# Two buffers for the rounded weight pieces, and the pieces made two steps later in a layer

## The chip, the cores and the metric

The kernel runs on one core of a Trainium2 chip. A core has five instruction streams that run side by side and meet only through semaphores: PE (TensorE, matrix products), DVE (VectorE), ACT (ScalarE), POOL (GpSimd) and SP (SyncE, which here only issues DMAs). The metric is the device time of one execution in microseconds. Before the change three runs gave 2940.89, 2938.77 and 2939.37 us, with a median of 2939.37 us. The profiled execution took 2940.01 us, and 2938.2 us lie between its first and its last instruction.

## The reference, cut to what matters

There are 64 sequences of 64 tokens with 128 features. A cross-attention layer comes first, and then six layers of local attention with a feed-forward part. The change touches only how the six matrices `Wqkv` (128 x 3072) are prepared. They are used here:

```python
for i in range(DEPTH):                                   # DEPTH = 6
    x = attn_layer(shift_tokens(x), Wqkv[i], q_scale[i], k_scale[i], Wo[i]) + x
    x = ffn_layer(shift_tokens(x), ln_g[i], ln_b[i], W1[i], b1[i], W2[i], b2[i]) + x

def attn_layer(x, Wqkv, qs, ksc, Wo):
    qkv = x @ Wqkv                                       # 16 heads of 64, for q, k and v
    ...                                                  # l2norm, rotary, softmax in windows of 32
    return out @ Wo
```

## The kernel before, in words

**Split products.** The product `x @ Wqkv` is done with rounded operands (type fp32r). Each weight is split into a rounded part `w_hi` and the rest `w_lo`, each input likewise into `xs_hi` and `xs_lo`, and three products are summed (`project`, L714 to L716). `Wqkv` is cut by columns into six pieces of 512.

**Pieces.** While layer L runs, the weights of layer L + 1 lie raw in `w_raw` and are split piece by piece. For piece i ACT rounds the 128 x 512 piece into `w_cut` (`cut_hi_at`, L1124). SP copies `w_cut` to memory outside the core (`w_parts[0, i]`, L353). POOL subtracts `w_cut` from the raw piece in place, which leaves the rest (`cut_lo_at`, L516). SP copies the rest out too (`w_parts[1, i]`, L355). When the last tile of layer L has used a piece of `w_hi` and `w_lo`, SP loads the new piece over it (`get_parts`, L364 and L365). There is one buffer `w_cut`. So the next rounding waits until the copy of the piece before has landed (`hi_put`) and until POOL has made the rest of the piece before (`lo_cut`).

**Steps.** A layer is 16 steps, q = 0 to 15, and each step feeds a quad of four sequences (256 tokens) into a software pipeline. In its step k, PE projects quad k and does the transposes, the scores and most of the attention of quad k - 1; ACT and POOL run the same quads one step later in their own numbering. The order of the work on each engine is written out by hand in a function `step` for each engine, and an engine takes its instructions strictly in that order. The pieces are made in steps `FIRST_CUT` to `FIRST_CUT + 5` of layers 0 to 4, thirty in all; layer 5 has none.

**What stands beside the pieces.** In ACT's step the rounding stands between `ffn_rstd` (L1230) and `exponent(k - 3, 1)` (L1175), the exponential of a softmax. In POOL's step the subtraction stands ahead of `normalise(k - 2, 1)` (L507), the scaling of the same softmax, and of a `rotary_sum` (L489). The semaphores of that softmax run from ACT's exponential to DVE's `row_sum` (L1598) and `row_inverse` (L1607), then to POOL's `normalise`, to PE's transposes of the probabilities (L823), to ACT's `evacuate_pt` (L1184), and to PE's `values` (L841), which begins with a tiny product at L576 that carries the wait.

**SP.** Its queue runs in one order for each layer: `put_parts` (twelve copies out), the load of the next raw weights (L384), `get_parts` (twelve loads), and `next_layer`, whose last DMA (L376) waits for the last feed-forward product of the old layer, which PE does in step 3 of the new one.

Of the kernel before, what the change touches and what calls it, by code (L numbers as in the profile page):

```python
# [7 lines left out]
F32 = mybir.dt.float32  # L8
F32R = mybir.dt.float32r
BF16 = mybir.dt.bfloat16  # L10
I32 = mybir.dt.int32
ALU = mybir.AluOpType
# [8 lines left out]
NQUAD = NTILE // 2  # L21
# [11 lines left out]
WCOL = [0, INNER, 512, INNER + 512, 2 * INNER, 2 * INNER + 512]  # L33
UNITS = 8
NEWTON = 9
FIRST_CUT = 4
PAIRS = DEPTH * NQUAD
TILES = DEPTH * NTILE

# [30 lines left out]
def transformer_program(nc, x, ctx_in, wgate, bgate, outnorm, wqkv, qscale, kscale, wo, w1, w2, vec,  # L70
                        rot_c, band_c, causal_c, out):
    with ExitStack() as stack:
        def sb(name, shape, dt=F32):
            return stack.enter_context(nc.sbuf_tensor(name, shape, dt))
# [4 lines left out]
        def sem(name):  # L79
            return stack.enter_context(nc.semaphore(name))  # L80
# [40 lines left out]
        w_raw = sb("w_raw", [128, 3 * INNER])  # L121
        w_hi = sb("w_hi", [128, 3 * INNER], F32R)
        w_lo = sb("w_lo", [128, 3 * INNER], F32R)
        w_cut = sb("w_cut", [128, 512], F32R)
        w_parts = nc.dram_tensor("w_parts", (2, 6, 128, 512), F32, kind="Internal").ap()
        wo_s = sb("wo_s", [128, 8, 128])
        w1_raw = sb("w1_raw", [128, 2 * FF])
# [104 lines left out]
        resid, xs_half, xs_ready, fx_ready, fn_step, h_ready, ffn_done = map(  # L232
            sem, ("resid", "xs_half", "xs_ready", "fx_ready", "fn_step", "h_ready", "ffn_done"))
        wlo_done, tabs_ready, vec_ready = sem("wlo_done"), sem("tabs_ready"), sem("vec_ready")
        hi_cut, lo_cut, hi_put, lo_put = sem("hi_cut"), sem("lo_cut"), sem("hi_put"), sem("lo_put")
        w_in = [sem(f"w_in{u}") for u in range(6)]
        ld_bias, bias_mm, gain_ready, w1_ready = sem("ld_bias"), sem("bias_mm"), sem("gain_ready"), sem("w1_ready")
        add_done, rv_done, pn_ready, xlo_half = sem("add_done"), sem("rv_done"), sem("pn_ready"), sem("xlo_half")
# [16 lines left out]
        def g3(ap, n):  # L255

            return ap.rearrange("p (a n) -> p a n", n=n)
# [48 lines left out]
        def later(L):  # L306

            return L > 0
# [12 lines left out]
        @block.sync  # L321
        def _(sp):
            xv = x.rearrange("(p t) d -> t p d", t=TOK)
            cv = ctx_in.rearrange("(p t) d -> t p d", t=TOK)
            for k, (first, end) in enumerate(PIECES):
                sl = slice(first * 512, end * 512)
                sp.dma_start(g3(xtok[:, sl], D), xv[:, 4 * first:4 * end, :]).then_inc(ld_x[k], 16)
                sp.dma_start(g3(ctok[:, sl], D), cv[:, 4 * first:4 * end, :]).then_inc(ld_ctx[k], 16)
                if k == 0:
                    sp.dma_start(wg[:], wgate.rearrange("(k p) g -> p k g", p=128)).then_inc(ld_gate, 16)  # L330
                    sp.dma_start(bg[:], bgate.partition_broadcast(128)).then_inc(ld_gate, 16)
            sp.dma_start(onorm[:], outnorm.partition_broadcast(128)).then_inc(ld_small, 16)
            sp.dma_start(causal[:], causal_c).then_inc(ld_small, 16)
            sp.dma_start(vecs_all[:], vec).then_inc(ld_vec, 16)
            sp.dma_start(w1_raw[:], w1[0]).then_inc(ld_w1, 16)
            for layer in range(1, DEPTH):
                sp.dma_start(w1_all[layer], w1[layer]).then_inc(ld_bias, 16)
            sp.dma_start(rot_base[:], rot_c).then_inc(ld_tab, 16)
            sp.dma_start(band_f[:], band_c).then_inc(ld_tab, 16)
            for k, src in enumerate((qscale, kscale)):  # L340
                rep = src.partition_broadcast(128)
                sp.dma_start(scales[:, :, k, :], rep).then_inc(ld_tab, 16)
            sp.dma_start(w_raw[:], wqkv[0]).then_inc(ld_wqkv, 16)
            sp.dma_start(wo_s[:], wo[0]).then_inc(ld_wo, 16)
            sp.dma_start(w2_s[:], w2[0]).then_inc(ld_w2, 16)
            def put_parts(L):

                for i in range(6):
                    sl = slice(WCOL[i], WCOL[i] + 512)
                    sp.wait_ge(hi_cut, 6 * L + i + 1)  # L350
                    if L > 0:
                        sp.wait_ge(w_in[i], 32 * L)
                    sp.dma_start(w_parts[0, i], w_cut[:].bitcast(F32)).then_inc(hi_put, 16)  # L353
                    sp.wait_ge(lo_cut, 6 * L + i + 1)
                    sp.dma_start(w_parts[1, i], w_raw[:, sl]).then_inc(lo_put, 16)  # L355
                sp.wait_ge(hi_put, 96 * L + 96)
                sp.wait_ge(lo_put, 96 * L + 96)

            def get_parts(L):

                for u in range(6):
                    sl = slice(WCOL[u], WCOL[u] + 512)
                    sp.wait_ge(qkv_mm, 6 * NTILE * L + 6 * NTILE - 5 + u)
                    sp.dma_start(w_hi[:, sl].bitcast(F32), w_parts[0, u]).then_inc(w_in[u], 16)  # L364
                    sp.dma_start(w_lo[:, sl].bitcast(F32), w_parts[1, u]).then_inc(w_in[u], 16)  # L365

            def next_layer(L):

                sp.wait_ge(wo_mm, NQUAD * L + NQUAD)
                sp.dma_start(wo_s[:], wo[L + 1]).then_inc(ld_wo, 16)  # L370

                sp.wait_ge(vec_ready, L + 1)
                sp.wait_ge(w1_ready, L + 1)
                sp.dma_start(w1_raw[:], w1[L + 1]).then_inc(ld_w1, 16)
                sp.wait_ge(w2_mm, NQUAD * L + NQUAD)
                sp.dma_start(w2_s[:], w2[L + 1]).then_inc(ld_w2, 16)  # L376

            sp.wait_ge(whi_done, 6)
            sp.wait_ge(wlo_done, 6)
            sp.dma_start(w_raw[:], wqkv[1]).then_inc(ld_wqkv, 16)  # L380
            for L in range(DEPTH - 1):
                put_parts(L)
                if L < DEPTH - 2:
                    sp.dma_start(w_raw[:], wqkv[L + 2]).then_inc(ld_wqkv, 16)  # L384
                get_parts(L)
                next_layer(L)
            ov = out.rearrange("(p t) d -> t p d", t=TOK)
            for k in range(UNITS):

                sp.wait_ge(end_add, k + 1)  # L390
                sp.dma_start(ov[:, 4 * k:4 * k + 4, :], g3(xtok[:, k * 512:(k + 1) * 512], D)).then_inc(stored, 16)
            sp.wait_ge(stored, 16 * UNITS)
# [3 lines left out]
        def _(pool):  # L396
            gps = nc.gpsimd
# [112 lines left out]
            def cut_lo_at(q, L, cut):  # L510

                if cut and FIRST_CUT <= q < FIRST_CUT + 6:
                    i = q - FIRST_CUT
                    sl = slice(WCOL[i], WCOL[i] + 512)
                    pool.wait_ge(hi_cut, 6 * L + i + 1)
                    gps.tensor_tensor(w_raw[:, sl], w_raw[:, sl], w_cut[:].bitcast(F32), ALU.subtract).then_inc(lo_cut, 1)  # L516

            def step(k, q, L, cut=False):

                stationary_lo(k - 1, 0, local(q, 1))  # L520
                rotary_sum(k - 2, 1, 2)
                scale_qk(k - 2, 0, 0)
                scale_qk(k - 2, 0, 1)
                scale_qk(k - 2, 0, 2)
                scale_qk(k - 2, 0, 3)
                scale_qk(k - 2, 1, 0)
                scale_qk(k - 2, 1, 1)
                rotary_sum(k - 2, 1, 3)
                scale_qk(k - 2, 1, 2)
                scale_qk(k - 2, 1, 3)  # L530
                stationary_lo(k - 1, 1, local(q, 1))
                rotary_sum(k - 1, 0, 0)
                rotary_sum(k - 1, 0, 1)
                rotary_sum(k - 1, 0, 2)
                normalise(k - 2, 0)
                rotary_sum(k - 1, 0, 3)
                rotary_sum(k - 1, 1, 0)
                cut_lo_at(q, L, cut)
                normalise(k - 2, 1)
                rotary_sum(k - 1, 1, 1)  # L540
# [18 lines left out]
            for u in range(1, 4):  # L559
                rotary_sum(0, 0, u, hoisted=True)  # L560
            for L in range(DEPTH):
                for q in range(10):
                    step(NQUAD * L + q, q, L, L < DEPTH - 1)
                for q in range(10, NQUAD):
                    step(NQUAD * L + q, q, L)
            for q in range(2):
                step(PAIRS + q, NQUAD + q, DEPTH)
# [397 lines left out]
        def _(act):  # L965
# [148 lines left out]
            def cut_hi_at(q, L, cut):  # L1114

                if cut and FIRST_CUT <= q < FIRST_CUT + 6:
                    i = q - FIRST_CUT
                    sl = slice(WCOL[i], WCOL[i] + 512)
                    if i == 0:
                        act.wait_ge(ld_wqkv, 16 * L + 32)  # L1120
                    if i > 0 or later(L):
                        act.wait_ge(hi_put, 96 * L + 16 * i)
                        act.wait_ge(lo_cut, 6 * L + i)
                    nc.scalar.copy(w_cut[:], w_raw[:, sl]).then_inc(hi_cut, 1)  # L1124

            def stationary_hi(p, a, j, settled, hoisted=False):

# [190 lines left out]
                    scale_w1(0)  # L1318
            act.wait_ge(x1_kept, UNITS)
            for L in range(DEPTH):  # L1320
                for q in range(10):
                    step(NQUAD * L + q, q, L, L < DEPTH - 1)
                for q in range(10, NQUAD):
                    step(NQUAD * L + q, q, L)
            for q in range(5):
                step(PAIRS + q, NQUAD + q, DEPTH)
# [440 lines left out]
```

## Time and profile before

| what | before |
|---|---|
| median of three runs | 2939.37 us |
| profiled execution | 2940.01 us |
| its span, first to last instruction | 2938.2 us |
| PE busy | 2803.2 us (95%) |
| DVE busy | 2619.1 us (89%) |
| POOL busy | 2366.9 us (81%) |
| ACT busy | 2281.2 us (78%) |
| mean granted clock of PE | 0.983 |

The profile is of one execution. The share of busy time is an average over the whole span, and steps with and without a piece differ. So the trace is read by steps: a row of a step that has a piece beside a row of a step that has none. An instruction that repeats in each step, at the same place in its engine's order, serves as a mark, and the distance of two marks is the length of a step.

### The profile page before, as it was taken

What the parts mean: (1) busy time and instruction counts of PE and PEld (TensorE: products, weight loads), DVE (VectorE), ACT (ScalarE), POOL (GpSimd) and SP (SyncE); (2) the same over time, 40 slices, a digit from 0 to 9 for tenths busy, and PEclk for the clock granted to TensorE, in tenths of its full rate; (3) what the DMA queues carried; (4) which work ended last, traced back from release to release, by engine and by line L of the source; (5) the groups of instructions that cost most, each with busy time, mean ns of one, the idle gap of its engine ahead of it and who ended that gap; (6) DMA issues with size and microseconds to landing.
All of it is one profiled execution on the core that took longest, in us unless ns stands there. A gap on an engine that the chain in (4) does not pass through costs nothing.

```text
span 2938.2 us, 98320 instructions
## 1 busy us (share of the span) xinstructions
PE 2803.2 (95%) x39235; PEld 2290.8 (78%) x39235; DVE 2619.1 (89%) x3947; ACT 2281.2 (78%) x4224; POOL 2366.9 (81%) x2215
## 2 busy tenths in 40 slices
PE   7788999998999999999999899999899999999997
PEld 4667788887778887778888778888777888888886
DVE  4688899998899998889999789999889999999995
ACT  3566788887878887788887788888777888888885
POOL 3787888887888887888888788888788888888883
PEclk9899999999999999999999999999999999999999
DMA  4000000100000010010010000010000001000001
GB/s 128 25 5 23 17 27 2 45 14 23 16 34 2 2 57 16 16 41 2 2 45 14 30 16 27 2 45 14 22 16 13 2 2 57 5 2 2 2 2 30
DMA packets 37318, 62.36 MB, mean 21 GB/s; under 512 B 5248, under 2 KB 18560, under 8 KB 36096
## 3 DMA queue, kind: packets, MB, share of 16 engines
q1 hardware_dynamic: 36864, 56.06, 5.7%
q8 instruction: 315, 5.16, 0.8%
q14 instruction: 139, 1.14, 0.1%
HBM read 38.23 MB, written 17.83 MB: 19 GB/s over the span
## 4 chain that ended last, share of the span: by engine, by line
PE 72%; POOL 11%; issue 10%; ACT 4%; DVE 3%; DMA 1%; POOLq 0%; SPq 0%; ACTq 0%; DVEq 0%
PE o L854 9%; POOL arena L489 6%; PE o L841 6%; PE s L810 5%; PE o L793 5%; PE s L823 5%; PE p L883 4%; PE p L793 4%; PE p L714 4%; PE p L715 4%; PE p L716 4%; PE p L896 3%; POOL arena L498 2%; PE s L883 2%; PE o L716 2%
## 5 line engine op out<-in xcount | busy, mean ns | idle before, releaser
L489 POOL TENSOR_TENSOR arena<-arena 128x512 f32<-128x512 f32 x768 | 974.9, 1286 | 18.4 <-DVE arena L1515 2.2
L498 POOL TENSOR_TENSOR arena<-arena,rinv 128x512 f32<-128x512 f32 x768 | 778.6, 1046 | 204.2 <-DVE rinv L1566 204.2
L507 POOL TENSOR_TENSOR es<-es,sinv 128x1024 f32<-128x1024 f32 x192 | 365.4, 1903 | 219.6 <-DVE sinv L1607 219.6
L1502 DVE TENSOR_REDUCE ss<-sq 128x8 f32<-128x512 f32 x768 | 498.9, 670 | 4.9 <-ACT sq L1147 4.7
L1175 ACT ACTIVATE es<-es 128x1024 f32<-128x1024 f32 x192 | 203.3, 1059 | 199.7 <-DVE es L1590 194.7
L854 PE MATMUL o<-oT,wo_s 128*128 128x256 f32 x1536 | 357.1, 385 | 0.0
L1515 DVE TENSOR_TENSOR arena<-p,tabs 128x1024 f32<-128x1024 f32 x288 | 350.1, 1216 | 3.5 <-ACT sq L1147 3.5
L1515 DVE TENSOR_TENSOR arena<-o,tabs 128x1024 f32<-128x1024 f32 x288 | 350.4, 1217 | 0.1
L1598 DVE TENSOR_REDUCE ssum<-es 128x16 f32<-128x1024 f32 x192 | 233.4, 1216 | 101.6 <-ACT es L1175 101.5
L854 PEld LDWEIGHTS o<-oT,wo_s 128*128 128x128 f32 x1536 | 284.0, 190 | 41.2
L714 PE MATMUL p<-w_hi,xs_hi 128*128 128x512 f32 x576 | 292.2, 507 | 4.5 <-DVE xT L1646 3.4
L1581 DVE TENSOR_REDUCE smax<-s 128x16 f32<-128x1024 f32 x192 | 229.2, 1194 | 56.6 <-PE s L810 56.6
L1184 ACT COPY pT<-s 128x1024 f32<-128x1024 f32 x192 | 194.3, 1012 | 70.4 <-PE s L823 63.3
L1515 DVE TENSOR_TENSOR arena<-t,tabs 128x1024 f32<-128x1024 f32 x192 | 233.3, 1215 | 7.3 <-ACT sq L1147 7.3
L793 PE MATMUL o<-ident,arena 128*128 128x128 f32 x1536 | 236.4, 277 | 2.8 <-DVE arena L1515 2.3
L793 PEld LDWEIGHTS p<-ident,arena 128*128 128x128 f32 x1536 | 191.4, 141 | 58.9 <-issue 3.8
L793 PE MATMUL p<-ident,arena 128*128 128x128 f32 x1536 | 231.5, 273 | 4.6 <-DVE arena L1515 3.3
L1590 DVE TENSOR_TENSOR es<-s,smax 128x1024 f32<-128x1024 f32 x192 | 232.6, 1212 | 0.2
L841 PE MATMUL o<-pT,vt 64*64 64x64 f32 x12288 | 230.9, 226 | 0.0
L715 PE MATMUL p<-w_lo,xs_hi 128*128 128x512 f32 x576 | 230.8, 401 | 0.0
L810 PEld LDWEIGHTS s<-kT,qT 64*64 64x64 f32 x12288 | 196.6, 134 | 43.4 <-issue 43.4
L716 PE MATMUL p<-w_hi,xs_lo 128*128 128x512 f32 x576 | 228.7, 397 | 0.0
(239 smaller groups left out, 6905.4 us busy)
## 6 DMA issues: line engine op xcount, KB each, us to landing
w_raw<-in_wqkv SPq DMA_DIRECT2D x6, 1536.0 KB, 6.7
w_parts<-w_cut SPq DMA_DIRECT2D x30, 256.0 KB, 2.0
w_parts<-w_raw SPq DMA_DIRECT2D x30, 256.0 KB, 2.1
w_hi<-w_parts SPq DMA_DIRECT2D x30, 256.0 KB, 3.0
w_lo<-w_parts SPq DMA_DIRECT2D x30, 256.0 KB, 3.9
wo_s<-in_wo SPq DMA_DIRECT2D x6, 512.0 KB, 3.7
out_x<-xtok SPq DMA_DIRECT2D x8, 256.0 KB, 2.8
w_raw<-in_w SPq DMA_DIRECT2D x6, 341.0 KB, 4.1
```

What stands on the lines that cost most here:

```text
L489: gps.tensor_tensor(total, cosine, sine[:, :, ::-1, :], ALU.add).then_inc(add_done, 1)
L498: gps.tensor_tensor(g3(ad[:, c, :], DH), g3(ad[:, c, :], DH), bc(rinv[:, 8 * c:8 * c + 8], DH), ALU.mult).then_inc(rv_done, 1)
L507: gps.tensor_tensor(g3(es[:, a, :], S), g3(es[:, a, :], S), bc(sinv[:, a, :], S), ALU.mult).then_inc(pn_ready, 1)
L714: mm(bk[:], xh, wh, start=True, stop=False)
L715: mm(bk[:], xh, wl, start=False, stop=False)
L716: mm(bk[:], xl, wh, start=False, stop=True).then_inc(qkv_mm, 1)
L793: last = nc.tensor.transpose(bk[:, k * 128:(k + 1) * 128], ad[:, 4 * a + u, k * 128:(k + 1) * 128], ident[:])
L810: last = mm(SC[h][HALVES[x], c:c + 64], qT[HALVES[h], a, K, s * 64:s * 64 + 64], kT[HALVES[h], a, K, s * 64:s * 64 + 64], start=False, sto ...
L841: last = mm(OT[s][HALVES[h], K * 64:K * 64 + 64], vt[HALVES[s], a, hd * DH:(hd + 1) * DH], pT[HALVES[s], a, c:c + 64], start=True, stop=True)
L854: last = mm(WOB[:, 0:256], wo_s[:, k, :], oT[:, k, :], start=(k == 0), stop=(k == 7))
L1502: v.tensor_reduce(ss[:, 8 * c:8 * c + 8], g3(sq[:, u, :], DH), AX_X, ALU.add).then_inc(ss_red, 1)
L1515: tt(both, twice, table, ALU.mult).then_inc(rope_done, 1)
```

## The change

There are two buffers, `w_cut[0]` and `w_cut[1]`, and piece i uses number i % 2. There are two semaphores, `hi_put[0]` and `hi_put[1]`, which count the copies out of each buffer. The rounding of piece i waits for the copy and the subtraction of piece i - 2 (before: i - 1). `FIRST_CUT` goes from 4 to 6, so the pieces are made in steps 6 to 11.

```diff
-FIRST_CUT = 4
+FIRST_CUT = 6
-        w_cut = sb("w_cut", [128, 512], F32R)
+        w_cut = [sb(f"w_cut{k}", [128, 512], F32R) for k in range(2)]
-        hi_cut, lo_cut, hi_put, lo_put = sem("hi_cut"), sem("lo_cut"), sem("hi_put"), sem("lo_put")
+        hi_cut, lo_cut, lo_put = sem("hi_cut"), sem("lo_cut"), sem("lo_put")
+        hi_put = [sem(f"hi_put{k}") for k in range(2)]
 # SP, put_parts
-                    sp.dma_start(w_parts[0, i], w_cut[:].bitcast(F32)).then_inc(hi_put, 16)
+                    sp.dma_start(w_parts[0, i], w_cut[i % 2][:].bitcast(F32)).then_inc(hi_put[i % 2], 16)
...
-                sp.wait_ge(hi_put, 96 * L + 96)
+                for k in range(2):
+                    sp.wait_ge(hi_put[k], 48 * L + 48)
 # POOL, cut_lo_at
-                    gps.tensor_tensor(w_raw[:, sl], w_raw[:, sl], w_cut[:].bitcast(F32), ALU.subtract).then_inc(lo_cut, 1)
+                    gps.tensor_tensor(w_raw[:, sl], w_raw[:, sl], w_cut[i % 2][:].bitcast(F32), ALU.subtract).then_inc(lo_cut, 1)
 # ACT, cut_hi_at
-                    if i > 0 or later(L):
-                        act.wait_ge(hi_put, 96 * L + 16 * i)
-                        act.wait_ge(lo_cut, 6 * L + i)
-                    nc.scalar.copy(w_cut[:], w_raw[:, sl]).then_inc(hi_cut, 1)
+                    if i > 1 or later(L):
+                        act.wait_ge(hi_put[i % 2], 48 * L + 16 * (i // 2))
+                        act.wait_ge(lo_cut, 6 * L + i - 1)
+                    nc.scalar.copy(w_cut[i % 2][:], w_raw[:, sl]).then_inc(hi_cut, 1)
 # POOL and ACT, the loops over the steps of a layer
-                for q in range(10):
+                for q in range(12):
                     step(NQUAD * L + q, q, L, L < DEPTH - 1)
-                for q in range(10, NQUAD):
+                for q in range(12, NQUAD):
                     step(NQUAD * L + q, q, L)
```

ACT's order in step 4 of layer 1 before, from the end of `stationary_hi` to `evacuate_pt`; the names are out<-in, and the brackets hold the semaphores that are waited for:

```order
L1138 CAST xs_hi<-xT 64x2x63
L1230 ACTIVATE frs<-fln 128x256 [waits fn_step,fln_done]
L1124 CAST w_cut<-w_raw 128x512 [waits lo_cut,hi_put,ld_wqkv]
L1175 ACTIVATE es<-es 128x1024 [waits s_sub]
L1184 COPY pT<-s 128x1024 [waits pv_mm,pt_mm]
```

ACT's order now in step 6 of layer 1, over the same stretch (the lines of the file are two further down):

```order
L1140 CAST xs_hi<-xT 64x2x63
L1232 ACTIVATE frs<-fln 128x256 [waits fn_step,fln_done]
L1126 CAST w_cut<-w_raw 128x512 [waits lo_cut,hi_put0,ld_wqkv]
L1177 ACTIVATE es<-es 128x1024 [waits s_sub]
L1186 COPY pT<-s 128x1024 [waits pv_mm,pt_mm]
```

The rounding stands at the same place of a step, two steps later, and waits on the count of one of two buffers. Steps 4 and 5 go from `ffn_rstd` straight to the exponential.

POOL's order in step 4 of layer 1 before, around the subtraction:

```order
L507 TENSOR_TENSOR es<-es,sinv 128x1024 [waits e_inv]
L489 TENSOR_TENSOR arena<-arena 128x512 [waits t_mm,rope_done] x2
L516 TENSOR_TENSOR w_raw<-w_raw,w_cut 128x512 [waits hi_cut]
L507 TENSOR_TENSOR es<-es,sinv 128x1024 [waits e_inv]
L489 TENSOR_TENSOR arena<-arena 128x512 [waits t_mm,rope_done]
L475 TENSOR_TENSOR xs_lo<-xT,xs_hi 64x128 [waits qkv_mm,xs_half]
```

POOL's order now in step 6 of layer 1, over the same stretch:

```order
L509 TENSOR_TENSOR es<-es,sinv 128x1024 [waits e_inv]
L491 TENSOR_TENSOR arena<-arena 128x512 [waits t_mm,rope_done] x2
L518 TENSOR_TENSOR w_raw<-w_raw,w_cut 128x512 [waits hi_cut]
L509 TENSOR_TENSOR es<-es,sinv 128x1024 [waits e_inv]
L491 TENSOR_TENSOR arena<-arena 128x512 [waits t_mm,rope_done]
L477 TENSOR_TENSOR xs_lo<-xT,xs_hi 64x128 [waits qkv_mm,xs_half]
```

The subtraction too keeps its place in a step, with the same wait, and moves by two steps. PE's and DVE's orders stay as they were, and SP's DMAs keep theirs.

## Rows read from the trace of the kernel before

**Rows 1.** The page: span, and the chain that ended last, by engine.
```profile
span 2938.2 us, 98320 instructions
PE 72%; POOL 11%; issue 10%; ACT 4%; DVE 3%; DMA 1%; POOLq 0%; SPq 0%; ACTq 0%; DVEq 0%
```

**Rows 2.** All that touches w_cut: durations min/median/max; ACT's idle time before the rounding.
```profile
L1124 ACT CAST w_cut<-w_raw x30: 601/617/619, 194.4 to 2208.5; 128x512 fp32r<-128x512 f32 x30
L516 POOL TENSOR_TENSOR w_raw<-w_raw,w_cut x30: 1266/1272/1287, 226.0 to 2237.8; 128x512 f32<-128x512 f32 x30
  POOL w_raw L516: 124.9, 21
  DMA w_parts<-w_cut: 38.0, 4
```

**Rows 3.** Windows between POOL's subtractions in layer 1, then three windows of 27.62 us.
```profile
core 0: us, PE busy (x) PEld busy (x) DVE busy (x) ACT busy (x) POOL busy (x), PEclk, DMA share, GB/s
685.79:721.69 35.90, 30.04 (x385) 24.93 (x384) 27.16 (x40) 23.46 (x43) 24.79 (x25) 0.90 0.08 29
721.69:753.20 31.51, 29.31 (x386) 24.11 (x385) 26.45 (x39) 23.46 (x43) 24.79 (x25) 0.95 0.05 19
753.20:783.86 30.66, 28.05 (x386) 22.77 (x385) 26.54 (x39) 23.47 (x43) 24.76 (x24) 1.00 0.05 19
...
845.16:872.78 27.62, 27.62 (x386) 22.86 (x385) 26.42 (x40) 22.95 (x43) 24.78 (x24) 1.00 0.19 69
...
900.40:928.02 27.62, 27.62 (x386) 22.85 (x385) 26.43 (x40) 22.95 (x43) 23.53 (x23) 1.00 0.01 2
```

**Rows 4.** Timeline of POOL (start, duration, idle before): scaling in steps without pieces.
```profile
873.86 1.90 POOL L507 TENSOR_TENSOR es<-es,sinv 128x1024 f32<-128x1024 f32 x1 [1.03 <-DVE sinv L1607]
...
901.48 1.90 POOL L507 TENSOR_TENSOR es<-es,sinv 128x1024 f32<-128x1024 f32 x1 [1.03 <-DVE sinv L1607]
```

**Rows 5.** Timeline of PE after the longest stall of layer 1.
```profile
693.33 0.16 PE L576 MATMUL o<-identb 128*128 128x1 bf16 x1 [5.86 <-ACT pT L1184]
...
695.93 0.63 PE L715 MATMUL p<-w_lo,xs_hi 128*128 128x512 f32 x1
...
714.88 0.40 PE L715 MATMUL o<-w_lo,xs_hi 128*128 128x512 f32 x1
```

**Rows 6.** Timeline of ACT around a rounding of layer 1, and a step later without one.
```profile
815.87 0.62 ACT L1124 CAST w_cut<-w_raw 128x512 fp32r<-128x512 f32 x1 [5.93 <-POOL w_raw L516]
816.39 1.05 ACT L1175 ACTIVATE es<-es 128x1024 f32<-128x1024 f32 x1
...
843.32 1.06 ACT L1175 ACTIVATE es<-es 128x1024 f32<-128x1024 f32 x1 [2.73 <-DVE es L1590]
```

**Rows 7.** Timeline of SP's DMA issues in layer 1.
```profile
687.50 0.33 SPq L376 DMA_DIRECT2D w_s<-in_w  x1
...
848.59 0.33 SPq L384 DMA_DIRECT2D w_raw<-in_wqkv  x1
1031.68 0.32 SPq L364 DMA_DIRECT2D w_hi<-w_parts  x1
```

**Rows 8.** Timeline of POOL: first and last subtraction of layers 0 and 4.
```profile
225.95 1.27 POOL L516 TENSOR_TENSOR w_raw<-w_raw,w_cut 128x512 f32<-128x512 f32 x1
...
380.95 1.27 POOL L516 TENSOR_TENSOR w_raw<-w_raw,w_cut 128x512 f32<-128x512 f32 x1
...
2078.37 1.27 POOL L516 TENSOR_TENSOR w_raw<-w_raw,w_cut 128x512 f32<-128x512 f32 x1
...
2237.76 1.29 POOL L516 TENSOR_TENSOR w_raw<-w_raw,w_cut 128x512 f32<-128x512 f32 x1
```

**Rows 9.** Timeline of POOL: the scaling right after layer 1's last subtraction.
```profile
846.39 1.91 POOL L507 TENSOR_TENSOR es<-es,sinv 128x1024 f32<-128x1024 f32 x1
```

**Rows 10.** Timeline of DVE beside layer 1's last subtraction, which runs from 845.16.
```profile
844.66 1.21 DVE L1598 TENSOR_REDUCE ssum<-es 128x16 f32<-128x1024 f32 x1
845.91 0.25 DVE L1607 RECIPROCAL sinv<-ssum 128x16 f32<-128x16 f32 x1
```

More of the change, by code:

```diff
@@ L1320, in _ @@
             for L in range(DEPTH):
-                for q in range(10):
+                for q in range(12):
                     step(NQUAD * L + q, q, L, L < DEPTH - 1)
-                for q in range(10, NQUAD):
+                for q in range(12, NQUAD):
                     step(NQUAD * L + q, q, L)
```

## The prediction

> **What bounds the kernel now.** I read the chain of waits first. It gives PE 72% of the span and POOL 11% [rows 1], so PE sets the end for most of the time, and the question is where PE stands still. Then I asked for everything that touches `w_cut`. Before 25 of its 30 roundings ACT sat idle, 124.9 us for POOL's subtraction (21 times) and 38.0 us for the copy out (4 times) [rows 2]. Idle time of ACT costs nothing by itself. What it costs PE is read from windows, cut at POOL's subtractions, so that each window is one step of layer 1 [rows 3].
>
> A step without pieces takes 27.62 us: the marks stand at 873.86 and 901.48 [rows 4]. PE is busy for 27.62 of 27.62 us there, so such a step runs at PE's own pace (last of [rows 3]). The windows that hold a wait of ACT are longer: 35.90, 31.51 and three of about 30.66 us (one of the three is shown). PE is idle in them for 35.90 - 30.04 = 5.86 us, for 2.20 us and for 2.61 us. In the first two PE is also slower at work: it needs 30.04 and 29.31 us for what takes 27.62, at a granted clock of 0.90 and 0.95 against 1.00. A matmul of L715 that takes 0.40 us at full pace took 0.63 us just after the 5.86 us stall [rows 5].
>
> The mechanism is a loop between ACT and POOL. ACT reached a rounding at 815.87 - 5.93 = 809.94 us, and waited until POOL had subtracted the piece before [rows 6]. Behind the rounding on ACT stands the exponential of the softmax. DVE's sum, POOL's scaling, PE's transposes and ACT's evacuation all follow from that one exponential, and PE's `values` waits at L576 for the last of them [rows 5]. In a step without a rounding ACT waits at that place anyway, 2.73 us, for DVE's subtraction [rows 6]. So ACT is late by about 5.93 + 0.62 - 2.73 = 3.8 us, and PE loses 2.6 us of it, the rest being its lead.
>
> The first gap of a layer is longer because SP stands in `next_layer`. The last DMA of that goes out at 687.50 us [rows 7], and only then can SP copy out the first piece, which was rounded long before. ACT waits for that copy, 38.0 / 4 = 9.5 us each time [rows 2].
>
> **The change, part by part.**
>
> *Two buffers.* Piece i now waits for the subtraction and the copy of piece i - 2. ACT reaches a rounding about 5.9 us before POOL is done with the piece before. The subtraction of piece i - 2 was done a step earlier, so 27.62 - 5.9 = 21.7 us before ACT asks. The copy of piece i - 2 stands in SP's queue behind the copy of the rest of piece i - 3, which waits for that subtraction; that is one more step back. Both waits are over when ACT comes to them, so I take their new cost at zero.
>
> What goes is the whole excess of the steps with a wait. Each layer has six pieces and five gaps between them, and the windows after the last subtraction are at 27.62 us again, so the excess lies between the first and the last subtraction.
> - Layer 1: from 685.79 to 845.16 is 159.37 us [rows 3]. Less 5 x 27.62 = 138.10, that is 21.27 us.
> - Layer 4: 2237.76 - 2078.37 = 159.39 us [rows 8], so 21.29 us. Layers 2 and 3 repeat the pattern, and I take 21.27 us for each.
> - Layer 0: 380.95 - 225.95 = 155.00 us [rows 8], so 16.90 us. It has no `next_layer` ahead of it, hence no wait for the copy.
> - Sum: 16.90 + 4 x 21.27 = 102.0 us.
>
> *Steps 6 to 11.* Two buffers alone would already serve the waits on the subtraction. The copy of the first piece would still be late when it is rounded in step 4, but only the third piece would ask for it, a step after it has landed. By step 6 SP has left `next_layer` by more than a step. I give the move nothing of its own. What it issues later: the twelve copies out go two steps later, and so does the load of the next raw weights, now at 848.59 us. SP then sits until 1031.68 us, when the old layer's last tile is done [rows 7]. That margin of 183.1 us falls by two steps to 183.1 - 55.2 = 127.9 us, still more than four steps. ACT and POOL lose a rounding and a subtraction in steps 4 and 5 and get them in 10 and 11, which ran at 27.62 us.
>
> *What stays.* Thirty roundings of 0.617 us and thirty subtractions of 1.272 us [rows 2] are still done. The rounding lies inside the 2.73 us in which ACT waits for DVE. The subtraction stands ahead of a scaling that waits 1.03 us for DVE in a step without one [rows 4]; 1.27 us does not fit into that by about 0.24 us. One subtraction of each layer already runs with no wait of ACT behind it, the last. There the scaling began at 846.39 us [rows 9]; a step earlier than the mark at 873.86 would be 846.24. So it slipped by 0.15 us, and that window still took 27.62 us with PE busy throughout (the window from 845.16 in [rows 3]). The bounds are therefore zero, by that row, and 30 x (1.27 + 0.62) = 56.7 us if neither were hidden. I take zero, since the row shows the very case; no gain below zero is left, as PE has no idle time in such a step.
>
> A rule of the Trainium skill speaks against that zero. The row first: the thirty subtractions took 1266 to 1287 ns [rows 2], and beside the last one DVE ran a sum and a reciprocal, each with one input [rows 10]. "SBUF — State Buffer", section "Who interferes with whom", says that a VectorE instruction with two SBUF inputs and a GpSimd one that reads SBUF shut each other out for the whole instruction. In the longer steps DVE stood idle for part of the time beside the subtraction, so the rule might only now begin to bite. By the rule at its worst the sum would be 102.0 - 30 x 1.27 = 63.9 us, by the row 102.0 us. The spread of 21 ns shows no subtraction that was shut out, and DVE's order beside it stays as it is.
>
> Sum against the profiled execution: 2940.01 - 102.0 = 2838.0 us. It is 0.6 us above the median of 2939.37 us, so the median should come to 2837.4 us.
>
> **The rivals.**
> - *The subtraction is not hidden.* Six in a row, each with a rounding in the same step, might add up where a single one did not. For it: the overhang of 0.24 us, and that each of the other subtractions was followed by a stall, which gave POOL time. Against it: with the subtraction POOL is busy 24.78 of 27.62 us (the window from 845.16 in [rows 3]), so it has 2.84 us in each step to make a slip good. At full price 30 x 1.27 = 38.1 us are lost: 2875.5 us.
> - *Only the wait for the copy goes.* If ACT's late exponential had another cause than the wait in front of it, the gaps of 30.66 and 31.51 us would stay, and only the surplus of the first gap would go: 4 x (35.90 - 31.51) = 17.6 us, so 2921.8 us. Against it: the exponential starts right behind the rounding, and the step that has no wait has no excess.
> - *Weights late at the end of a layer, slower than before.* SP's copies end two steps later, and the loads of the next layer's pieces stand behind them in the same queue. If the copies or the raw load were to outlast the margin of 127.9 us, PE would stand at the opening of five layers. It is slower than before once each opening waits over 102.0 / 5 = 20.4 us; a whole step each time costs 5 x 27.62 = 138 us, so 2837.4 + 138 = 2975 us. Against it: the raw load goes out 3.4 us after the last subtraction began, and nothing in SP's queue between is new.
> - *The change does not do what it says.* If SP's order made one of the two counts trail by a step, ACT would wait as now, and the time would be 2939 us.
>
> **How the numbers follow.** The forecast gets 0.86, since each of its terms is a row of a step that is in this very state. The subtraction that is not hidden gets 0.07, the partial gain 0.03, no effect 0.02, and late weights 0.02. The predicted time is the forecast's, 2837.4 us. Its own spread: layer 0 has no step of the same kind without a piece, and the first steps of a layer are taken as equal to the later ones, which I put at 1 us for each of five layers, so 2832 us at the low end. At the high end I let a third of the subtractions show, 38.1 / 3 = 12.7 us, so 2850 us. That holds most of the 0.86 and a little of the next case, some 0.85 in all. A measurement of this kernel tells about 0.2% (5.9 us) from no change. Faster than that: 0.86 + 0.07 + 0.03 = 0.96; within it 0.02; slower 0.02.
>
> **What the profile after would show.** ACT's idle time before the rounding should fall from 162.9 us to a few us, and its idle time before the exponential in steps 6 to 11 should be 2.73 less 0.62, about 2.1 us. The distance of two subtractions should be 27.6 us, with PE busy throughout at a clock of 1.00. The page's PE busy time should fall by the slow matmuls, about 2.4 + 1.7 + 3 x 0.4 = 5.3 us for each of layers 1 to 4. A distance of 28 to 29 us would show the subtraction on the path, a wait of SP's loads that ends after PE is ready would show late weights, and a gap of PE at L576 that is still there would show my chain wrong.

## The result and the profile after

The kernel after takes 2834.06 us (median of four runs, 2830.56 to 2835.95), beside 2939.07 us for the kernel before in the same comparison. The ratio is 0.9641, with a 95% interval of 0.9624 to 0.9658: 105.0 us, or 3.6%, are gone. The forecast was 2837.4 us, a ratio of 0.9653 to the 2939.37 us that it started from; that lies inside the interval. The profiled execution took 2835.95 us.

The page of the kernel after (span, busy times by engine, and the chain that ended last, by engine):

```profile
span 2832.6 us, 98320 instructions
...
PE 2776.2 (98%) x39235; PEld 2272.8 (80%) x39235; DVE 2616.8 (92%) x3947; ACT 2281.2 (81%) x4224; POOL 2368.6 (84%) x2215
...
PE 92%; DVE 3%; issue 2%; POOL 1%; ACT 1%; DMA 0%; SPq 0%; POOLq 0%; DVEq 0%; ACTq 0%
```

In [rows 1] the chain was PE for 72% and POOL for 11%; now it is PE for 92% and POOL for 1%. ACT and POOL are busy for the same time as before to within 2 us, so the same work is done, and POOL and ACT have nearly left the chain. PE's busy time fell by 2803.2 - 2776.2 = 27.0 us, with the same 39235 matmuls.

All that touches `w_cut` in the kernel after (count, then durations min/median/max in ns, then first and last start):

```profile
L1126 ACT CAST w_cut<-w_raw x30: 602/602/605, 246.4 to 2156.1; 128x512 fp32r<-128x512 f32 x30
...
L518 POOL TENSOR_TENSOR w_raw<-w_raw,w_cut x30: 1271/1282/1296, 278.7 to 2188.3; 128x512 f32<-128x512 f32 x30
its engine sat idle before it (us, times) until:
who waited for it (us, times):
```

Both lists are empty. The 124.9 and 38.0 us of [rows 2] are gone, and no engine but SP, whose copies follow them, waits for a rounding or a subtraction. Windows between POOL's subtractions in layer 1 (length, then busy time of PE, PE's weight loads, DVE, ACT and POOL, then granted clock, DMA share, GB/s):

```profile
721.63:749.24 27.61, 27.61 (x386) 22.84 (x385) 26.41 (x40) 23.46 (x44) 24.77 (x25) 1.00 0.06 22
749.24:776.87 27.63, 27.63 (x386) 22.86 (x385) 26.43 (x40) 23.47 (x44) 24.79 (x25) 1.00 0.06 21
...
832.10:859.72 27.62, 27.62 (x386) 22.86 (x385) 26.42 (x40) 22.96 (x43) 24.79 (x25) 1.00 0.06 21
```

The first two answer to the first two windows of [rows 3], which were 35.90 and 31.51 us. The third is the last gap of the layer, which took 30.66 us before, from 814.50 to 845.16. A step with a piece now takes what a step without one takes, and PE is busy throughout at a granted clock of 1.00. ACT beside the rounding of one piece, and POOL beside the subtraction of the same piece a step later (start, duration, operation, idle time before and what ended it):

```profile
772.19 0.60 ACT L1126 CAST w_cut<-w_raw 128x512 fp32r<-128x512 f32 x1
775.01 1.06 ACT L1177 ACTIVATE es<-es 128x1024 f32<-128x1024 f32 x1 [2.22 <-DVE es L1592]
```

```profile
804.49 1.27 POOL L518 TENSOR_TENSOR w_raw<-w_raw,w_cut 128x512 f32<-128x512 f32 x1
805.72 1.90 POOL L509 TENSOR_TENSOR es<-es,sinv 128x1024 f32<-128x1024 f32 x1
```

The rounding stands in time that ACT would wait for DVE anyway: 2.22 us are left of the 2.73 us of [rows 6]. POOL's scaling follows the subtraction with no idle time and ends at 807.62 us. PE asks for it soon after:

```profile
808.08 1.03 PE L825 MATMUL s<-ident,es 128*128 128x128 f32 x8
```

So 808.08 - 807.62 = 0.46 us are left between POOL's scaling and PE's transposes. That small number is tested below.

### The profile page after: what moved, and what is told of

It is laid out like the page before. It is cut to its first block, busy times and chain, and to the rows that moved or that the text cites. A ratio compares the mean times of both kernels' runs of the same rounds, so it can differ in the third digit from the quotient of the medians.

```text
span 2832.6 us, 98320 instructions
## 1 busy us (share of the span) xinstructions
PE 2776.2 (98%) x39235; PEld 2272.8 (80%) x39235; DVE 2616.8 (92%) x3947; ACT 2281.2 (81%) x4224; POOL 2368.6 (84%) x2215
## 3 DMA queue, kind: packets, MB, share of 16 engines
q14 instruction: 139, 1.14, 0.1%
## 4 chain that ended last, share of the span: by engine, by line
PE 92%; DVE 3%; issue 2%; POOL 1%; ACT 1%; DMA 0%; SPq 0%; POOLq 0%; DVEq 0%; ACTq 0%
PE o L856 12%; PE s L812 7%; PE o L843 7%; PE o L795 6%; PE s L825 6%; PE p L885 6%; PE p L795 6%; PE p L716 5%; PE p L717 5%; PE p L718 4%; PE p L898 4%; PE s L885 3%; PE o L718 2%; PE o L716 2%; PE o L717 2%; PE s L806 2%
## 5 line engine op out<-in xcount | busy, mean ns | idle before, releaser
L1504 DVE TENSOR_REDUCE ss<-sq 128x8 f32<-128x512 f32 x768 | 499.4, 671 | 1.9 <-ACT sq L1149 1.7
L1158 ACT COPY vt<-p 128x512 f32<-128x512 f32 x288 | 161.6, 596 | 78.9 <-PE o L843 78.9
```

The source lines that it names most:

```text
L1504: v.tensor_reduce(ss[:, 8 * c:8 * c + 8], g3(sq[:, u, :], DH), AX_X, ALU.add).then_inc(ss_red, 1)
```

## The experiments

My theory was that ACT's wait for the subtraction costs time only because the exponential is queued behind it, that two buffers remove that wait, that the later steps add nothing to that, and that the thirty roundings and subtractions are then hidden. Seven kernels test its parts. Each was timed in the same comparison as the kernel before, which took 2936.56 us beside the first four below and 2939.71 us beside the last three. The full change of 2834.06 us, beside 2939.07 us, is what they are held against; so a difference of two or three us between comparisons says nothing.

### Two buffers, old steps

```diff
-FIRST_CUT = 6
+FIRST_CUT = 4
```

(against the kernel after)

> Two buffers, with the pieces left in steps 4 to 9. My theory: the loop between ACT and POOL is the whole cost, and two buffers open it. The first copy out of layers 1 to 4 still leaves SP late, about 2.5 us after ACT would round the second piece, but only the third piece asks for it, a step later. So ACT has no idle time before a rounding, two subtractions lie 27.6 us apart, and the time is that of the change as made, 2834 us within 6 us. Rival (the later steps are a needed part, because SP's late copy still holds ACT): the first gap of layers 1 to 4 keeps its surplus over the plain step, 35.9 - 27.6 = 8.3 us, so 2834 + 4 x 8.3 = 2867 us.

Measured: 2834.30 us, ratio to before 0.9657 (0.9636 to 0.9677). That is the time of the whole change. ACT's second rounding of layer 1 and SP's first copy of that layer, in this kernel's timelines:

```profile
659.56 0.60 ACT L1126 CAST w_cut<-w_raw 128x512 fp32r<-128x512 f32 x1
```

```profile
665.96 0.33 SPq L378 DMA_DIRECT2D w_s<-in_w  x1
666.38 1.14 SPq L354 DMA_DIRECT2D w_parts<-w_cut  x1
```

SP is as late as before: it leaves `next_layer` at 665.96 us and copies the first piece out at 666.38. But ACT has rounded the second piece into the other buffer 6.8 us earlier, with no idle time. (I had expected SP to be late by about 2.5 us; it is late by 6.8 us, and that costs nothing, since only the third piece asks for the copy.) The first window between subtractions shows what is left of the old first gap:

```profile
664.27:691.93 27.66, 27.66 (x385) 22.62 (x384) 26.86 (x41) 23.42 (x44) 24.72 (x25) 1.00 0.11 38
```

It is 27.66 us, so the rival's 35.9 us is out. With two buffers the later steps are worth nothing that these intervals, of about 0.2% each way, would show.

### One buffer, later steps

```diff
-FIRST_CUT = 4
+FIRST_CUT = 6
...
-                for q in range(10):
+                for q in range(12):
...
```

(against the kernel before; both loops on ACT and POOL)

> One buffer, with the pieces in steps 6 to 11. My theory: the wait for the copy goes (SP has left the old layer by then), the waits for the subtraction stay. Each of five layers keeps the excess that layer 0 had before, 16.9 us, so 2834 + 5 x 16.9 = 2918.5 us, and ACT's idle time before the rounding is 25 x 5.9 = 148 us, all of it for POOL. Rival (the steps were the cause and the buffer is not needed): 2834 us, with no idle time of ACT there.

Measured: 2924.97 us, ratio 0.9962 (0.9947 to 0.9977), 90.9 us slower than the whole change. ACT's idle time before the rounding has one entry, and it is POOL's; the windows are those between the subtractions of layer 1:

```profile
  POOL w_raw L516: 148.7, 25
```

```profile
739.29:771.19 31.90, 29.48 (x386) 24.19 (x385) 26.70 (x39) 23.57 (x43) 24.79 (x24) 0.95 0.05 19
771.19:802.72 31.53, 29.33 (x386) 24.14 (x385) 26.68 (x39) 23.45 (x43) 24.77 (x24) 0.95 0.05 19
802.72:834.04 31.32, 29.12 (x386) 24.06 (x385) 26.53 (x39) 23.44 (x43) 24.80 (x25) 0.95 0.05 18
834.04:864.70 30.66, 28.05 (x386) 22.78 (x385) 26.55 (x39) 23.45 (x43) 24.77 (x25) 1.00 0.06 20
```

The mechanism is as expected: 25 waits of 5.9 us, and none for a copy. So the later steps alone take away the wait for the copy, and that is worth 2936.56 - 2924.97 = 11.6 us (0.4%, with an interval that lies below 1). The time was 6.5 us above my 2918.5. I had taken layer 0's excess of 16.9 us for every layer. Here the five gaps of layer 1 sum to 156.06 us, which is 17.96 us above 5 x 27.62 = 138.10. Most of that 1.06 us more is in the third window: at 31.32 us it is longer than the next by 0.66 us, though PE is idle for 2.2 us in the one and 2.6 us in the other. Its granted clock is 0.95 against 1.00. The same wait of ACT has two prices, and they go with the clock. The rest is in the first window, 31.90 us here and 31.57 us in layer 0 before.

### The whole change with the wait kept

```diff
-                    if i > 1 or later(L):
-                        act.wait_ge(hi_put[i % 2], 48 * L + 16 * (i // 2))
-                        act.wait_ge(lo_cut, 6 * L + i - 1)
+                    if i > 0 or later(L):
+                        since(act, hi_put[i % 2], 48 * L + 16 * (i // 2))
+                        act.wait_ge(lo_cut, 6 * L + i)
```

(against the kernel after)

> The change as made, two buffers and steps 6 to 11, but ACT still waits for the subtraction of the piece before (lo_cut at 6 L + i in place of 6 L + i - 1). The copies out are waited for by their own buffer's count. My theory: the subtraction's count alone is the wait, so 2918.5 us as with the move alone, with 5.9 us of idle time before 25 roundings. Rival (the count of the copies, or the shared buffer itself, held ACT, and POOL was only named because it came last): 2834 us.

Measured: 2923.50 us, ratio 0.9958 (0.9943 to 0.9972). In this kernel, too, ACT's idle time before the rounding is POOL's alone:

```profile
  POOL w_raw L518: 148.3, 25
```

There are two buffers and two counts of copies here, and the count in one wait, higher by one, is what differs from the change in all five layers. It costs 2923.50 - 2834.06 = 89.4 us. So ACT's wait for POOL's subtraction of the piece before is the cause. The copies are not; in the old steps their lateness only adds the 11.6 us of the run above.

### One buffer, the rounding behind the exponential

```diff
                 ffn_rstd(k - 5)
-                cut_hi_at(q, L, cut)
                 exponent(k - 3, 1)
                 evacuate_pt(k - 3, 0)
                 ffn_input(k - 4, local(q, 4))
                 square_qk(k - 2, 1, 2)
+                cut_hi_at(q, L, cut)
                 evacuate_v(k - 2, 0, 0)
```

(against the kernel with one buffer and later steps)

> One buffer, pieces in steps 6 to 11, and in ACT's step the rounding stands behind the exponential and the first square (ahead of the evacuation of v) in place of ahead of the exponential. My theory: what costs is not that one buffer is shared but that the exponential is queued behind the wait. At the new place ACT comes about 1 us after POOL's subtraction has ended, and has 0.83 us of idle time for 0.62 us of rounding, so 2834 us within 6 us. Rival (one buffer costs wherever the rounding stands): 2918 us as with the move alone.

Measured: 2833.27 us, ratio 0.9650 (0.9635 to 0.9664). With the pieces in steps 6 to 11, the second buffer is not needed at all if the rounding moves a few instructions. ACT's timeline in this kernel, and POOL's subtraction of the piece before:

```profile
719.94 1.06 ACT L1175 ACTIVATE es<-es 128x1024 f32<-128x1024 f32 x1 [2.74 <-DVE es L1590]
...
723.97 0.62 ACT L1124 CAST w_cut<-w_raw 128x512 fp32r<-128x512 f32 x1
724.78 1.07 ACT L1156 COPY vt<-p 128x512 f32<-128x512 f32 x2 [0.19 <-PE o L841]
```

```profile
721.79 1.28 POOL L516 TENSOR_TENSOR w_raw<-w_raw,w_cut 128x512 f32<-128x512 f32 x1
```

The exponential goes out on time. The rounding starts 0.90 us after the subtraction has ended, finds the buffer free, and fills most of an idle stretch: 0.19 us are left of the wait for PE. The window from 721.79 to 749.41, between two subtractions, is 27.62 us with PE busy throughout. This is the strongest support for the theory: with the same buffer and the same work, 91.7 us go when the exponential no longer stands behind the rounding. At the new place ACT has no wait left either, so the run does not show a wait of ACT that stands and costs nothing.

### A second pass of POOL

```diff
...
+                    gps.tensor_tensor(w_raw[:, sl], w_raw[:, sl], cst[:, 1:2].broadcast_to([128, 512]), ALU.mult).then_inc(twice, 1)
+                    pool.wait_ge(twice, 6 * L + i + 1)
                     gps.tensor_tensor(w_raw[:, sl], w_raw[:, sl], w_cut[i % 2][:].bitcast(F32), ALU.subtract).then_inc(lo_cut, 1)
```

(against the kernel after)

> The change as made, with a second pass of POOL over each piece (a product with a column of ones, same tile, in front of the subtraction), so about 1.27 us more of POOL in each of thirty steps. My theory: the subtraction is hidden because the scaling behind it has 0.46 us left before PE asks for it (0.62 us in a step without a piece). A second pass overruns that by 1.27 - 0.46 = 0.8 us, PE stands still for it, and 30 x 0.8 = 24 us are lost: 2858 us, two subtractions 28.4 us apart. Rival 1 (POOL is covered by its idle share of the step, 2.84 us): nothing is lost, 2834 us. Rival 2 (a piece's POOL work is on the path in full): 30 x 1.27 = 38 us, 2872 us.

Measured: 2862.04 us, ratio 0.9740 (0.9724 to 0.9756), so 28.0 us are lost. Two windows between subtractions and one of a step without pieces; then POOL and PE around the start of the second window:

```profile
727.28:755.75 28.47, 27.83 (x385) 22.80 (x385) 27.16 (x40) 23.48 (x44) 25.83 (x25) 1.00 0.06 21
755.75:784.21 28.46, 27.79 (x385) 22.76 (x385) 27.13 (x40) 23.46 (x43) 25.81 (x24) 1.00 0.06 21
898.08:925.70 27.62, 27.62 (x385) 22.85 (x385) 26.43 (x40) 22.96 (x43) 23.54 (x23) 1.00 0.01 2
```

```profile
754.61 1.06 POOL L519 TENSOR_TENSOR w_raw<-w_raw,cst 128x512 f32<-128x512 f32 x1
755.75 1.28 POOL L521 TENSOR_TENSOR w_raw<-w_raw,w_cut 128x512 f32<-128x512 f32 x1
756.98 1.91 POOL L510 TENSOR_TENSOR es<-es,sinv 128x1024 f32<-128x1024 f32 x1
```

```profile
757.98 0.40 PE L721 MATMUL p<-w_hi,xs_lo 128*128 128x512 f32 x1
759.04 1.06 PE L828 MATMUL s<-ident,es 128*128 128x128 f32 x8 [0.67 <-POOL es L510]
```

The extra pass delays the subtraction by 755.75 - 754.61 = 1.14 us. Less the 0.46 us that were left, that is 0.68 us, and PE stands still for 0.67 us at the transposes. Both rivals are out: the idle 2.84 us of POOL's step do not cover the pass, and the pass is not on the path in full. The step is longer by 0.85 us, so 30 x 0.85 = 25.5 us. My 24 us came near that with two terms that were off: the pass takes 1.06 us and not 1.27, and the step loses more than the stall. Of the 0.85 us, 0.67 us is the stall that is named; the other 0.2 us appear as PE busy time (27.83 against 27.62 us). They are an overlap that is lost. In the kernel after, the same two instructions stand like this:

```profile
807.85 0.39 PE L718 MATMUL p<-w_hi,xs_lo 128*128 128x512 f32 x1
808.08 1.03 PE L825 MATMUL s<-ident,es 128*128 128x128 f32 x8
```

There the transposes start 0.23 us after the matmul ahead of them, while it is still recorded as running. Here they start 1.06 us after it, 0.83 us later, and of those 0.83 us PE is recorded as busy for 0.16 us, the end of that matmul.

### Nearly no subtraction

```diff
+                    one = slice(WCOL[i], WCOL[i] + 1)
-                    gps.tensor_tensor(w_raw[:, sl], w_raw[:, sl], w_cut[i % 2][:].bitcast(F32), ALU.subtract).then_inc(lo_cut, 1)
+                    gps.tensor_tensor(w_raw[:, one], w_raw[:, one], w_cut[i % 2][:, 0:1].bitcast(F32), ALU.subtract).then_inc(lo_cut, 1)
```

(against the kernel after)

> The change as made, but POOL subtracts one column of each piece in place of 512, which leaves out nearly all of the rest's computation. My theory: the subtraction is hidden, so 2834 us within 6 us. Rival (the overhang of 0.24 us over POOL's 1.03 us of idle time, or more of it, reaches PE): up to 30 x 1.27 = 38 us less, at the overhang alone 30 x 0.24 = 7 us less, 2827 us.

The kernel leaves out the subtraction in 511 of the 512 columns of each piece; they go out raw. Measured: 2834.69 us, ratio 0.9647 (0.9633 to 0.9661). The subtraction's durations in this kernel are these:

```profile
L519 POOL TENSOR_TENSOR w_raw<-w_raw,w_cut x30: 185/194/203, 275.8 to 2185.5; 128x1 f32<-128x1 f32 x30
```

Thirty times 1282 - 194 = 1088 ns are taken from POOL, 32.6 us in all, and the time does not move beyond its interval. The subtraction is hidden in full.

### The last six steps of a layer

```diff
-FIRST_CUT = 6
+FIRST_CUT = 10
```

(against the kernel after; the loops then take all 16 steps with pieces allowed)

> The change as made, with the pieces in steps 10 to 15, the last six of a layer. SP then ends its copies four steps later still. It waited 127.5 us for the layer's last tile with the pieces in steps 6 to 11; four steps take 110.5 us of that, so 17 us are left. My theory: the weights are still in time, 2834 us within 6 us, and SP's longest wait for PE falls to about 17 us. Rival (late weights, slower): the raw load of 1.5 MB or the last copies run into the layer's end, PE stands at the opening of five layers, and if each loses 10 us the time is 2884 us.

Measured: 2835.91 us, ratio 0.9652 (0.9637 to 0.9666), the same as the change. SP's waits for PE at the loads of the new pieces, in this kernel (total, times, longest; L365 is the first load of the last layer), and the DMAs at the end of layer 1:

```profile
SPq L366 <- PE p L718: 84.1, 14, 17.1
...
SPq L365 <- PE p L718: 17.4, 1, 17.4
```

```profile
974.55 0.33 SPq L386 DMA_DIRECT2D w_raw<-in_wqkv  x1
991.89 0.32 SPq L366 DMA_DIRECT2D w_hi<-w_parts  x1
```

The first load of each layer waits for 17.0 to 17.4 us, where I had worked out 17. So even the latest steps that a layer has leave the weights in time. The rival of late weights would need steps that don't exist.

## Why the prediction was right, point by point

- **PE sets the pace, and a plain step is 27.62 us.** This held: PE is busy 27.62 of 27.62 us in the windows after, and the chain is PE for 92%.
- **The loop of ACT and POOL.** Shown. Keeping one number of one wait brings 89.4 us of the cost back, and with one buffer, moving the rounding behind the exponential takes it away again.
- **The sum of 102.0 us.** The excess between the subtractions is gone in all five layers; in layer 1, 721.63 to 859.72 is 138.09 us, or 5 x 27.62 less 0.01. The comparison gave 105.0 us, and the two profiled spans differ by 105.6. The 3 us between are within the noise of the comparison; in the two profiles most of them lies where I had said that I had no row: the first steps of layer 0. Windows from one scaling of POOL to the next there, first after and then before:

```profile
167.40:193.60 26.20, 23.00 (x349) 17.34 (x350) 24.61 (x34) 17.61 (x32) 23.48 (x23) 0.93 0.01 2
...
219.90:246.80 26.90, 26.40 (x379) 21.49 (x378) 25.98 (x39) 23.25 (x43) 23.62 (x24) 1.00 0.01 2
```

```profile
168.10:195.10 27.00, 23.68 (x349) 18.50 (x350) 23.65 (x34) 18.16 (x33) 23.55 (x23) 0.87 0.01 2
```

  Layer 0's step that lost its piece takes 26.90 us, not 27.62, as the feed-forward part is not yet full there (379 matmuls against 385). That is 0.7 us. Another 0.8 us come from a step that the change does not touch, which ran at a clock of 0.93 in one profile and 0.87 in the other, and 0.7 us from an earlier start (167.40 against 168.10). The last two are of single executions, and I count them to neither kernel.
- **The later steps are worth nothing of their own.** Right with two buffers (2834.30 us in the old steps). With one buffer they are worth 11.6 us, by the copy that SP can make in time. One reading was off, without effect: by step 6 SP was to have left `next_layer` by more than a step. It left at 668.18 us, as the row below shows, and layer 1's first rounding starts at 689.33 us, so 21 us lie between, which is less than a step.

```profile
668.18 0.33 SPq L378 DMA_DIRECT2D w_s<-in_w  x1
```

- **A part that was mis-sized.** The rival in which only the wait for the copy goes was priced at 17.6 us, as 4 x (35.90 - 31.51). The kernel with one buffer and later steps does just that, and it is 11.6 us faster. The step that failed is the gap that was put in the place of the first one: with the copy's wait gone the first windows of layer 1 were 31.90, 31.53 and 31.32 us, where the sum had 31.51, 31.51 and 30.66. So a lower clock came in three windows of this layer, not in two. That term had no weight in the forecast, where all waits go.
- **The slow matmuls.** PE's busy time was to fall by 5.3 us in each of layers 1 to 4, 21.2 us in all, and it fell by 27.0. Layer 0 was left out there, though it too had windows at a clock of 0.95. And the term of 3 x 0.4 us, for windows at a clock of 1.00, is not slow matmuls: it is overlap lost at stalls, as in the run with a second pass.
- **Rounding and subtraction cost nothing.** Right. For the subtraction it is now bounded from both sides: taking 1.09 us of POOL out of thirty steps gains nothing, adding 1.14 us loses 28.0 us. For the rounding it rests on the 2.22 us that ACT still waits behind it; no run takes it out alone. The bound of 56.7 us was far off the truth, but the row of the one subtraction without a stall behind it had told so: the scaling after it was 0.15 us late, as it is now (0.46 us are left, 0.62 in a step without a piece).
- **The rule on the port that POOL and DVE share.** The subtractions take 1271 to 1296 ns, beside 1266 to 1287 in [rows 2]. Before, DVE worked beside five of the thirty, the last of each layer; now it works beside all thirty, with the sum and the reciprocal of [rows 10] and one more sum (L1504). The median rose by 10 ns, from 1272 to 1282. "SBUF — State Buffer" of the Trainium skill, section "Who interferes with whom", speaks of DVE instructions with two SBUF inputs; those three have one, so the subtractions here do not test the rule itself.
- **Late weights.** Out: the margin of 127.9 us that was worked out is there, as SP waits for PE by 127.5 to 127.9 us at each layer's end, and even with the pieces in the last six steps 17 us are left.

## What to carry to other kernels

On an engine that takes its work in order, look at what stands behind a waiting instruction: an idle engine that is not the bound still stops the bound if a link of its chain is queued behind the wait. There are two cures, a second buffer (it takes the wait away) and another place in the order (it takes the chain out from behind the waiting instruction); here each gave about 3.5%, and the second needs no memory. The second was run only with the pieces in the later steps, where SP's copy is in time. Read the price from steps that differ in one thing: if some instance of the work already runs without the wait, as the last subtraction of each layer did, its window tells what all of them will take.

## What the runs showed of the hardware

A stall of PE can cost more than its length, and not always the same. In the kernel with one buffer and later steps PE stood idle for the same time at the same instruction in two steps of layer 1:

```profile
743.26 0.16 PE L576 MATMUL o<-identb 128*128 128x1 bf16 x1 [2.19 <-ACT pT L1184]
...
838.01 0.16 PE L576 MATMUL o<-identb 128*128 128x1 bf16 x1 [2.20 <-ACT pT L1184]
```

In the window of the first the granted clock was 0.95 and PE needed 29.48 us for its work; in the window of the second it was 1.00 and PE needed 28.05 us. About 2 us behind each of the two stalls the rows read so (length, busy times, then the granted clock as the third number from the end):

```profile
745.20:747.60 2.40, 2.40 (x12) 2.03 (x10) 2.40 (x4) 1.12 (x3) 2.32 (x4) 0.50 0.00 0
840.00:842.40 2.40, 2.22 (x14) 1.67 (x14) 2.37 (x5) 1.72 (x3) 2.32 (x4) 1.00 0.01 3
```

Behind the first stall the clock stood at the lower of its two levels for a stretch (0.50, that is 1.2 GHz in place of 2.4), and behind the second it did not. In the kernel before, a matmul of 0.40 us took 0.63 us behind the stall of 5.86 us [rows 5]. Of the 21.27 us that a layer lost before, 5.4 us were busy time of PE and not idle time (30.04 + 29.31 + 3 x 28.05 less 5 x 27.62). By the windows at a clock of 1.00, a step with a waiting rounding is busy for 28.05 us; PE stands still three times in it, for 2.20, 0.23 and 0.18 us in the window from 834.04. What lies above that in the other two, 1.99 + 1.26 = 3.25 us, is my estimate of the slow matmuls; the other 5 x 0.43 us is then overlap lost at the stalls, as in the run with a second pass. A wait that is removed gives both back with it. I can tell that the clock fell after some of these stalls and not after others, but what decides it is left open.
